# The second expert product with tokens on the partitions, the causal mask added first, and norm statistics per tile

## The diff under test

Four things. (1) In stage M the "down" products have the activations stationary and w2 moving, one product for each tile of tokens, so the sum has tokens on the partitions; yt, its copy and the "proj" steps of M are gone, and VectorE adds the residual in the "down" step itself, with the scale 1/64 in the same instruction. (2) In stage B the two mask products come first, as a step "mask" of their own that opens the two banks, and the scores are added to them in three blocks of 128 keys in place of one of 256 and one of 128. (3) The residual sum and the statistics of the norms go tile by tile, with a semaphore for each. (4) GpSimd scales and splits w2 in four pieces instead of one instruction each.

```diff
-M end 1 | M cut 3 1 | M down 2 3 | M up 3 2
-M up 3 3 | M down 3 0 | M gate 3 3 | M proj 2 | M down 3 1 | M down 3 2 | M down 3 3 | M end 2 | M proj 3 | M end 3
+M end 1 | M cut 3 1 | M down 2 3 | M up 3 2 | M up 3 3 | M down 3 0 | M gate 3 3
+M down 3 1 | M down 3 2 | M down 3 3 | M end 2 | M end 3
...
-B max 0 0 | ... | B max 0 1
+B mask 0 0 | B max 0 0 | ... | B mask 0 1 | B max 0 1
...
                 if at == ("W", "split", 4):
-                    pool.tensor_scalar(w2s[:, :, :], w2s[:, :, :], W2_SCALE, 0.0, ALU.mult, ALU.add).then_inc(w2_scaled, 1)
+                    for i in range(W_PIECES):
+                        fs = cut(i, NF, W_PIECES)
+                        last = pool.tensor_scalar(w2s[:, fs, :], w2s[:, fs, :], W2_SCALE, 0.0, ALU.mult, ALU.add)
+                    last.then_inc(w2_scaled, 1)
...
-                if step == "down" and at in a_at:
-                    act.activation(yt[u][:, :], ps[:, 0:T], ACT.Copy, scale=1.0 / W2_SCALE).then_inc(a_free, 1)
...
+                if step == "mask":
+                    if (u, args[1]) == (0, 0):
+                        pe.wait_ge(loaded["mask"], loads_of["mask"])
+                    for i in range(2):
+                        pe.matmul(ps[:, i * BANK + P:i * BANK + 3 * P], big[:, :], masks[:, :].unsqueeze(1).to_broadcast([P, 2, P]),
+                                  start=True, stop=False)
                 if step == "max":
...
-                    for qt in (1, 0):
+                    blocks = ((1, 0, T), (0, 0, T)) if s == "A" else ((1, P, P), (0, 0, P), (1, 0, P))
+                    for qt, key, keys in blocks:
                         for i in range(2):
                             g = GROUP * (2 * pair + i)
-                            keys = T if s == "A" or qt == 1 else P
-                            to = i * BANK + (0 if qt == 1 else T)
-                            last = pe.matmul(ps[:, to:to + keys], qk[u][g:g + DATA, q, 0, qt * P:(qt + 1) * P], qk[u][g:g + DATA, q, 1, 0:keys],
-                                             start=s == "A" or qt == 1, stop=s == "A")
-                    if s == "B":
-                        for i in range(2):
-                            last = pe.matmul(ps[:, i * BANK + P:i * BANK + 3 * P], big[:, :], masks[:, :].unsqueeze(1).to_broadcast([P, 2, P]),
-                                             start=False, stop=True)
+                            to = i * BANK + (key if qt == 1 else T)
+                            last = pe.matmul(ps[:, to:to + keys], qk[u][g:g + DATA, q, 0, qt * P:(qt + 1) * P], qk[u][g:g + DATA, q, 1, key:key + keys],
+                                             start=s == "A", stop=s == "A" or (qt, key) == (1, 0))
...
                 if step == "proj":
-                    if s == "M":
-                        pe.wait_ge(a_free, a_done("M", "down", u, UPS - 1))
-                        for i in range(TILES):
-                            last = pe.transpose(ps[:, i * P:(i + 1) * P], yt[u][:, i * P:(i + 1) * P], idf[:, :])
...
                     for k in range(UPS):
                         f = UPS * c + k
-                        if (u, c) in CUTS:
-                            last = three(ps[:, 0:T], lambda a: w2h[:, a, f, :], lambda b: h[:, b, k, :], start=f == 0, stop=f == NF - 1)
-                        else:
-                            last = pe.matmul(ps[:, 0:T], w2s[:, f, :], h[:, k, :], start=f == 0, stop=f == NF - 1)
+                        for i in range(TILES):
+                            tokens = slice(i * P, (i + 1) * P)
+                            opens_bank, ends = (f, i) == (0, 0), (f, i) == (NF - 1, TILES - 1)
+                            if (u, c) in CUTS:
+                                last = three(ps[:, tokens], lambda a: h[:, a, k, tokens], lambda b: w2h[:, b, f, :], start=opens_bank, stop=ends)
+                            else:
+                                last = pe.matmul(ps[:, tokens], h[:, k, tokens], w2s[:, f, :], start=opens_bank, stop=ends)
...
-                if step == "proj":
+                if step == "proj" or step == "down" and at in d_at:
                     dve.wait_ge(made, u + 1)
-                    dve.tensor_tensor(dst[u][:, :, :], ps[:, 0:T].rearrange("p (t c) -> p t c", t=TILES), res[u][:, :, :], ALU.add).then_inc(d_free, 1)
-                    dve.wait_ge(d_free, d_done(s, "proj", u))
-                    last = stats_of(dst, u)
+                    for i in range(TILES):
+                        part = ps[:, i * P:(i + 1) * P]
+                        if s == "M":
+                            last = dve.scalar_tensor_tensor(dst[u][:, i, :], part, 1.0 / W2_SCALE, res[u][:, i, :], ALU.mult, ALU.add)
+                        else:
+                            last = dve.tensor_tensor(dst[u][:, i, :], part, res[u][:, i, :], ALU.add)
+                        last.then_inc(d_free if i == TILES - 1 else summed, 1)
+                    last = stats_of(dst, u, d_done(*at))
```

More of the change, by code:

```diff
@@ L57 @@
 B pack 0 | A ot 1 | B qk 0 | A proj 1 | A pv 2 0 | A z 1 | A exp 2 6 | A exp 2 7 | A pv 2 1 | A pv 2 2 | A mt 3 0
[L58 to L76, removed]
@@ L77 @@
-M gate 2 1 | M cut 2 0 | M cut 2 1 | M down 1 3 | M proj 0 | M up 2 2 | M up 2 3 | M logits 3 | M gate 2 2 | M cut 2 2
-M gate 2 3 | M up 3 0 | M up 3 1 | M down 2 0 | M down 2 1 | M rank 3 | M tanh 3 | M route 3 | M proj 1 | M down 2 2
-M turn 3 | M gate 3 0 | M gate 3 1 | M gate 3 2 | M end 0 | M cut 3 0 | M end 1 | M cut 3 1 | M down 2 3 | M up 3 2
-M up 3 3 | M down 3 0 | M gate 3 3 | M proj 2 | M down 3 1 | M down 3 2 | M down 3 3 | M end 2 | M proj 3 | M end 3
+A pv 2 3 | B mask 0 0 | B max 0 0 | B pack 1 | B v 0 | B mask 0 1 | B max 0 1 | B mask 0 2 | B max 0 2 | B in 1
@@ new lines @@
+A exp 3 0 | B mask 0 3 | B max 0 3 | W load 8 | A ut 2 | A exp 3 1 | B mask 0 4 | B max 0 4 | B qk 1 | A exp 3 2
+B mask 0 5 | B max 0 5 | A pv 3 0 | A exp 3 3 | B mask 0 6 | B max 0 6 | A ot 2 | B mask 0 7 | B max 0 7 | A exp 3 4
+A pv 3 1 | B mt 0 0 | W load 9 | A exp 3 5 | B mask 1 0 | B max 1 0 | A xpb 3 | B mask 1 1 | B max 1 1 | A exp 3 6
+B mask 1 2 | B max 1 2 | B mask 1 3 | B max 1 3 | B exp 0 0 | A proj 2 | A exp 3 7 | B pack 2 | A pv 3 2 | B exp 0 1
+B mask 1 4 | B max 1 4 | B mask 1 5 | B max 1 5 | A pv 3 3 | B exp 0 2 | B exp 0 3 | A z 2 | B mask 1 6 | B max 1 6
@@ new lines @@
+B in 2 | B pv 0 0 | B exp 0 4 | B exp 0 5 | B mask 1 7 | B max 1 7 | B qk 2 | B pv 0 1 | B mt 1 0 | B exp 0 6
+B exp 0 7 | A ut 3 | W busy 7 | B v 1 | B v 2 | A ot 3 | B pv 0 2 | B pv 0 3 | B exp 1 0 | B exp 1 1 | B mask 2 0
+B max 2 0 | B exp 1 2 | B mask 2 1 | B max 2 1 | B exp 1 3 | B mask 2 2 | B max 2 2 | B exp 1 4 | B exp 1 5 | B pack 3
+A proj 3 | B pv 1 0 | B mask 2 3 | B max 2 3 | B exp 1 6 | B ut 0 | W busy 8 | W busy 9 | A z 3 | B exp 1 7
+B mask 2 4 | B max 2 4 | B in 3 | B pv 1 1 | B mask 2 5 | B max 2 5 | B qk 3 | B mask 2 6 | B max 2 6 | B mask 2 7
@@ new lines @@
+B max 2 7 | W split 3 | W busy 10 | B pv 1 2 | B pv 1 3 | B mt 2 0 | B ut 1 | W split 4 | B ot 0 | B mask 3 0
+B max 3 0 | B v 3 | B exp 2 0 | B mask 3 1 | B max 3 1 | B ot 1 | B exp 2 1 | B mask 3 2 | B max 3 2 | B exp 2 2
+B mask 3 3 | B max 3 3 | B exp 2 3 | B exp 2 4 | B mask 3 4 | B max 3 4 | B exp 2 5 | B mask 3 5 | B max 3 5
+B mask 3 6 | B max 3 6 | B mt 3 0 | B pv 2 0 | B mask 3 7 | B max 3 7 | B exp 2 6 | B exp 2 7 | B proj 0 | B pv 2 1
+B mt 3 1 | B exp 3 0 | B exp 3 1 | B pv 2 2 | B pv 2 3 | B exp 3 2 | B exp 3 3 | B z 0 | B ut 2 | B exp 3 4 | B proj 1
@@ new lines @@
+B exp 3 5 | M in 0 | B pv 3 0 | B exp 3 6 | B exp 3 7 | B pv 3 1 | M logits 0 | M up 0 0 | M up 0 1 | M rank 0
+M route 0 | M tanh 0 | B z 1 | M up 0 2 | B pv 3 2 | M turn 0 | B pv 3 3 | M gate 0 0 | M gate 0 1 | M in 1
+W busy 11 | M cut 0 0 | M gate 0 2 | B ut 3 | M cut 0 1 | M cut 0 2 | M up 0 3 | B ot 2 | M up 1 0 | M logits 1
+M tanh 1 | M gate 0 3 | M rank 1 | M route 1 | M down 0 0 | M up 1 1 | M down 0 1 | B proj 2 | M down 0 2 | M turn 1
+B ot 3 | M cut 1 0 | M gate 1 0 | B z 2 | M gate 1 1 | M cut 1 1 | M down 0 3 | B proj 3 | M in 2 | M up 1 2
@@ new lines @@
+M up 1 3 | M gate 1 2 | M gate 1 3 | M down 1 0 | M rank 2 | M route 2 | M logits 2 | M cut 1 2 | M up 2 0
+M down 1 1 | M tanh 2 | B z 3 | M up 2 1 | M down 1 2 | M turn 2 | M in 3 | M gate 2 0 | M gate 2 1 | M cut 2 0
+M cut 2 1 | M down 1 3 | M up 2 2 | M up 2 3 | M logits 3 | M gate 2 2 | M cut 2 2 | M gate 2 3 | M up 3 0 | M up 3 1
+M down 2 0 | M down 2 1 | M rank 3 | M tanh 3 | M route 3 | M down 2 2 | M turn 3 | M gate 3 0 | M gate 3 1
+M gate 3 2 | M end 0 | M cut 3 0 | M end 1 | M cut 3 1 | M down 2 3 | M up 3 2 | M up 3 3 | M down 3 0 | M gate 3 3
@@ L90 @@
 D_STEPS = {("A", "in"), ("B", "in"), ("M", "in"), ("A", "qk"), ("B", "qk"), ("A", "max"), ("B", "max"), ("A", "ut"),
-           ("B", "ut"), ("A", "proj"), ("B", "proj"), ("M", "proj"), ("M", "gate"), ("W", "bias")}
```

(88 more changed lines are left out.)

## What the kernel has to compute

```python
x = layernorm(x + attention_a(x))            # (32, 256, 128), 16 heads of 8, rotary, no mask
att = q @ k.T / sqrt(8)
att = where(tril, att, -inf)                 # attention_b is causal
x1 = x + softmax(att) @ v @ c_proj_w
h = gelu(layernorm(x1) @ w1)                 # 8 experts of 256: 2048 columns
y = sum over the 2 chosen experts e of gate[e] * (h[e] @ w2[e])
x = layernorm(x1 + y)
```

## Baseline

| | before |
|---|---|
| median of 3 runs | 190.98 us (190.34 to 192.56) |
| the profiled execution: span of the slowest core | 191.7 us (cores 187.5 to 191.7) |
| PE busy | 170.0 us (89%) |
| DVE busy | 152.7 us (80%) |
| ACT busy | 113.5 us (59%) |
| POOL busy | 92.0 us (48%) |
| chain that ended last, by engine | PE 51%, DVE 27%, ACT 10%, issue 7%, DMA 3% |

### Its profile

One profiled execution on the slowest core, in us unless ns is written; L12 is line 12 of the kernel. 1 busy time (PEld: TensorE's weight loads), 2 busy tenths in 40 slices (PEclk: granted clock), 3 DMA queues, 4 the chain that ended last, 5 costly groups with the idle time before them and its releaser, 6 DMA issues.

```text
span 191.7 us, 4646 instructions; the slowest of 8 cores (187.5 to 191.7 us)
## 1 busy us (share of the span) xinstructions
PE 170.0 (89%) x1857; PEld 107.5 (56%) x1857; DVE 152.7 (80%) x291; ACT 113.5 (59%) x182; POOL 92.0 (48%) x119
## 2 busy tenths in 40 slices
PE   8764699798998699999999989999999999998980
PEld 5551355443444354445646544566887887886860
DVE  7699999799989477797388999764868897986753
ACT  3230016668796535968784896998745755855400
POOL 6069526280050600037479278891571970953611
PEclk9997579999999957999999999999999999999998
DMA  5632305216200200520200200000000000000020
GB/s 128 153 99 56 110 1 134 65 56 140 57 5 0 87 0 0 142 55 3 84 3 0 89 2 4 1 3 0 3 0 0 5 0 3 0 0 2 18 68 27
DMA packets 12080, 7.69 MB, mean 40 GB/s; under 512 B 1929, under 2 KB 11914, under 8 KB 12058
## 3 DMA queue, kind: packets, MB, share of 16 engines
q1 hardware_dynamic: 11770, 7.06, 13.6%
q10 hardware_dynamic: 288, 0.33, 0.8%
HBM read 3.65 MB, written 0.52 MB: 22 GB/s over the span
## 4 chain that ended last, share of the span: by engine, by line
PE 51%; DVE 27%; ACT 10%; issue 7%; DMA 3%; POOLq 0%; POOL 0%; ACTq 0%; DVEq 0%
PE psum L582 13%; DVE mx L865 12%; PE psum L702 10%; PE psum L686 5%; ACT pt L543 5%; PE psum L660 5%; PE psum L656 4%; DMA pt<-in_w_a 3%; DVE hid L921 3%; PE psum L726 2%; DVE rot L847 2%; PE psum L711 2%; PE psum L773 2%; PE psum L587 2%; PE psum L755 2%
## 5 line engine op out<-in xcount | busy, mean ns | idle before, releaser
L543 ACT ACTIVATE pt<-psum 128x1024 f32<-128x1024 f32 (+1 forms) x64 | 55.8, 917 | 12.7 <-PE psum L686 12.6
L865 DVE TENSOR_REDUCE mx<-psum 128x4 bf16<-128x1024 f32 x32 | 37.1, 1218 | 2.3 <-PE psum L656 2.2
L868 DVE TENSOR_REDUCE mx<-psum 128x6 bf16<-128x768 f32 x32 | 29.4, 954 | 8.8 <-PE psum L660 8.6
L656 PE MATMUL psum<-qk 31*128 31x256 f16 (+1 forms) x256 | 23.3, 277 | 8.8 <-DVE mx L865 2.4
L484 POOL TENSOR_TENSOR cuts<-hid,cuts 128x1024 f16<-128x1024 f32 x11 | 23.3, 2134 | 16.0 <-ACT cuts L568 16.0
L463 POOL TENSOR_SCALAR_AFFINE_SELECT pt<-pt 128x512 f32<-128x512 f32 x32 | 20.2, 642 | 21.7 <-ACT pt L543 21.1
L702 PE MATMUL psum<-pt,v 128*32 128x256 f32 (+1 forms) x512 | 30.1, 358 | 0.1
L469 POOL TENSOR_TENSOR rstd<-ve,halfc 128x2 f32<-128x2 f32 (+1 forms) x12 | 9.8, 816 | 34.4 <-DVE ve L888 20.0
L921 DVE TENSOR_TENSOR hid<-hid,psum 128x1024 f32<-128x1024 f32 x16 | 19.0, 1216 | 6.0 <-ACT hid L559 3.8
L582 PE MATMUL psum<-xs,w1s 128*128 128x256 f16 x192 | 22.6, 273 | 0.0
L686 PE MATMUL psum<-qk 32*128 32x256 f16 (+1 forms) x256 | 19.6, 263 | 1.2 <-DVE mx L865 0.7
(11 more groups left out here) (115 smaller groups left out, 261.8 us busy)
## 6 DMA issues: line engine op xcount, KB each, us to landing
qk<-qs SPq DMA_DIRECT2D x24, 128.0 KB, 2.2
hid<-in_w SPq DMA_DIRECT2D x8, 128.0 KB, 2.7
w2s<-in_w SPq DMA_DIRECT2D x8, 128.0 KB, 2.8
xin<-in_x SPq DMA_DIRECT2D x4, 128.0 KB, 5.0
out<-z SPq DMA_DIRECT2D x4, 128.0 KB, 1.8
ropes<-in_rope SPq DMA_DIRECT2D x1, 256.0 KB, 4.6
pt<-in_w_a ACTq DMA_DIRECT2D x1, 192.0 KB, 5.8
pt<-in_w_b SPq DMA_DIRECT2D x1, 192.0 KB, 3.5
```

The costliest lines, as they stand in the source:

```text
L543: act.activation(pt[pt_at[at] % PT_SLOTS][:, :, 0:n], src, ACT.Exp, scale=SCALE).then_inc(a_free, 1)
L656: last = pe.matmul(ps[:, to:to + keys], qk[u][g:g + DATA, q, 0, qt * P:(qt + 1) * P], qk[u][g:g + DATA, q, 1, 0:keys], start=s == "A" or q ...
L865: dve.tensor_reduce(mx[u][:, 1:3, heads], ps[:, :].rearrange("p (h t n) -> p t h n", t=TILES, h=2), AX.X, ALU.max).then_inc(d_free, 1)
L868: dve.tensor_reduce(mx[u][:, :, heads], blocks, AX.X, ALU.max).then_inc(d_free, 1)
```

## On the chip

The edit cost 2.6% of the run time.

| | before | changed |
|---|---|---|
| median | 191.77 us (4 runs, 190.34 to 192.65) | 197.78 us (4 runs, 195.16 to 198.73) |
| ratio to before | | 1.0257, interval 1.0177 to 1.0338 |
| profiled execution, span | 191.7 us (cores 187.5 to 191.7) | 195.9 us (cores 189.8 to 195.9) |
| PE busy | 170.0 us (1857 products) | 174.5 us (2085) |
| DVE, ACT, POOL busy | 152.7, 113.5, 92.0 us | 154.3, 113.3, 93.0 us |

The account below looks back on a forecast made before the run. TensorE was taken to carry the chain of waits in stage M and share it with ScalarE and VectorE in stage B. Stage M 1.3 us less, stage B 0.3 more: 1.0 us less, 190.0 us, range 187.9 to 192.2.

Parts of the forecast that it names:

- The end loses 1.0 us: End of kernel, last product to residual sum: copy of yt (0.38 us), turn and hand-overs, 1.0 us, removed whole.
- The turns of the earlier units give 0.7 us: Stage M: three turns of earlier units stand in the chain with 0.22 us each; removing them saves 0.7 us.
- VectorE's sum of unit 2 makes the gate product of the last block up to 0.4 us late: Stage M: VectorE's sum and statistics of unit 2, some 1.4 us, now precede the last gate product; up to 0.4 us late.
- Twice the products of half the columns cost nearly the same: Stage M down products: steps of 110 ns at 256 columns and 56 ns at 128, so doubling their number costs nearly nothing.
- Two more products for each mask step cost 0.01 us each, 0.3 us in all, since the mask stays right ahead of its scores: Stage B, 32 steps: same columns in two more products each, 0.01 us allowed each, no gain, 0.3 us more.
- The strongest rival: Loads and products don't hide: 132 products at 0.02 us, 32 mask steps at 0.08, 5.2 us, 194.9 us; slower by over 1%: 0.15.
- Stage M gives 1.3 us: Stage M in all: 1.7 us saved at the end and turns, less 0.4 us for VectorE's lateness, 1.3 us less.
- Statistics by tile and the pieces of w2 at nothing: Tile-wise norm statistics and GpSimd's split of w2 in pieces: put at nothing in the sum.

## Looking back

### Why the prediction was wrong

The prediction was 190.0 us, range 187.9 to 192.2; the changed kernel took 197.78 us against 191.77 us, 2.6% more.

The main cause is stage B, where the mask products became steps of their own ahead of their scores and the scores came in three blocks for two. With scores and mask put back as they were and all else of the change kept, the kernel went from 1.0257 to 1.0082 of the time before, and stage B from about 71.3 to 68.8 us on cores that kept their clock. The order is the larger part of it: it made TensorE busy for 1.6 us more, the third block for 0.4 us. The second cause is the place of VectorE's sums in stage M: put back alone, they took the up products' stretch from 52.8 to 51.2 us and the kernel to 1.0144. With both undone it took 0.9974 (0.9930 to 1.0019).

- "The end loses 1.0 us": right. From the last product to the sum it is 0.03 us where it was 1.0 us, and the stretch behind the last up product fell from 10.5 or 10.6 us to 9.6 or 9.7 us on every core.
- "The turns of the earlier units give 0.7 us": nothing of it was left. The chain showed two of them with 0.22 us each, not three, and with the sums at their old places and no turns stage M was 51.1 to 51.2 us, as before.
- "VectorE's sum of unit 2 makes the gate product of the last block up to 0.4 us late": it cost nothing. On core 0 that product ended at 182.98 us (181.76 + 1.22), while TensorE worked without a gap from 181.19 to 185.08 us. Nor do the prediction's own numbers give 0.4: 182.51 + 1.4 is the 183.9 us at which it let the reader start.
- "Twice the products of half the columns cost nearly the same": right for the second expert product. A sixteen-bit down step of 24 products took 1.34 us where one of 12 took 1.31 us, and a 32-bit one 1.89 us for 1.83 us. Over 11 and 5 steps that is 0.6 us, about what the removed turns were to give.
- "Two more products for each mask step cost 0.01 us each, 0.3 us in all, since the mask stays right ahead of its scores": this step failed. It counted columns and looked at the mask and its own scores, not at what the score products had next to them on the other side. Before, an exp step stood right ahead of the scores in 18 of 32 places, and in the groups read the scores started as little as 0.01 and 0.19 us after its products. With the mask in between, which takes all rows, one such group took 0.88 us in place of 0.76 and another 0.87 in place of 0.51. The whole stage lost 2.5 us on cores that kept their clock: 68.5 to 68.8 us before, 69.3 to 70.0 with the mask last and three blocks, 70.8 to 71.4 as changed. TensorE's busy time in it was 64.5 to 64.7, 65.2, and 66.8 to 66.9 us; with 18 of the 32 masks moved ahead of the exp steps it was back at 64.4 to 64.6 us, though waits of TensorE for ScalarE and VectorE then took most of the gain. How much of the order's price is lost overlap and how much the change between products of 32 and of 128 rows is open.
- The strongest rival, 0.08 us for each of 32 mask steps from loads and products that don't hide, had the right total and for the most part a wrong reason: the additional pair of products was 0.4 us of TensorE's busy time. Its other half, 0.02 us for each of 132 doubled products, didn't come: 0.03 us for a whole step of 12.
- "Stage M gives 1.3 us" over all: it lost 1.6 us up to the last up product. The step that failed is that it asked where VectorE's sum moves to for unit 2 alone. The sum of unit 0 stood after the last down step of unit 1 and now stands before the sum and the xs of the next, where TensorE then waited 0.43 us for xs and 0.70 us for the gates. About 1 us of VectorE's delay ahead of this xs is a small addition that took 1.75 us beside GpSimd's subtraction in place of 0.70 us. That the place of the sums makes the 1.6 us is shown by the run that moved them back.
- "Statistics by tile and the pieces of w2 at nothing": within the loss they played no part, since stage B and stage M came back with them left in.
- The clock was left out. On cores that kept it, the change costs 2.5 + 1.6 - 0.9 = 3.2 us; the kernel lost 4.9 us (0.0257 of 191.8). The profiled slowest core went from 191.7 to 195.9 us, 4.2 us: stage B 4.2 us more, of which 2.6 us is the loss of cores that kept their clock and 1.6 us a longer stretch at 1.2 GHz; stage M 1.7 us more; the end 1.0 us less; what lies ahead of stage B 0.7 us less. The deeper drop is no accident of one profile. The lowest mean granted clock of a core was 0.935 to 0.944 in all four runs of the changed kernel (0.943 and 0.944 in the two that the ratio rests on), and 0.931 to 0.940 in four of the five with only the sums put back (0.955 in the fifth), but 0.947 to 0.960 in the ten with the mask last and two blocks and 0.948 to 0.957 in the ten with both undone, as in thirteen runs of the kernel before (0.948 to 0.955). So the long drop goes with the changed stage B. Whether the order or the third block brings it is not settled: the one run with the mask last and three blocks had 0.936, the one with the masks ahead of the exp steps 0.957.

### What to carry to other kernels

Before a product is moved or put in a step of its own, read on the timeline what starts while its old neighbour still runs. Here products on different row groups started 0.01 us apart, and a product of all rows put between them took the pair from 0.51 to 0.87 us, at the same columns. Then compare the engine's busy time in the stage as well as the stage's length: moving the masks away from the exp steps gave back 2.3 us of busy time and only 0.7 us of the stage, since new waits filled the rest. When the reader of a result changes, look at every unit for what now stands behind that reader in its engine's fixed order, not only at the last one. And where a clock drop sets the slowest core, compare the stages of cores that kept their clock: stage M and the end agree within 0.1 us there and stage B within 0.3 to 0.9 us, where the runs of one kernel spread by over 2 us.

### What was not expected of the hardware

Some small VectorE operations take many times their usual time while GpSimd subtracts one large tile from another. Timeline of all engines, core 0 of the changed kernel:

```profile
154.06 2.13 POOL L499 TENSOR_TENSOR cuts<-hid,cuts 128x1024 f16<-128x1024 f32 x1 [1.36 <-ACT cuts L583]
154.20 2.13 DVE L922 TENSOR_TENSOR ahead<-ahead,ties 128x128 f32<-128x128 f32 x1
```

The same comparison with the ties took 0.29 us for unit 1. The addition to 128x2 elements took 1.75 us at 149.63 us, while GpSimd subtracted from 149.22 to 151.36 us, against 0.17 us elsewhere. The Trainium skill, "GPSIMD Engine Reference", section Key points, says that GpSimd shares its SBUF interfaces with VectorE, with contention for instructions that have two SBUF inputs or run in a 2-port mode. The comparison, with two such inputs, agrees. The addition has one tensor input; no run here tells in which mode it ran. The kernel before has such collisions too (on core 0, 1.89 us for a product with 128x16 elements and 2.14 us for the comparison of unit 3), so the change did not bring them in. It moved them: the addition that took 1.75 us at 149.63 us, ahead of the xs that TensorE waited for, took 0.57 us in its place before and 0.70 us with the sums put back. That makes VectorE's place in the order worth more there than the sum of its usual durations.
